# More filler matmuls before and between the transposes of the input, in an attention + expert kernel

### What is the reference?

```python
xn = _layernorm(x, axis=-1)            # x: (4, 1024, 128), float32
# attention: 16 heads of 64, causal, softmax((q k^T) * sqrt(64)) v, then linear_m1
# ffn: shared expert + top 3 of 31 routed experts (128 -> 128 -> 128, gelu), gates from softmax(xn @ Wr + br)
x = x + _L0_attn_ref(xn, query_mat, key_mat, value_mat, linear_m1) + _L0_ffn_ref(xn, ws1, bs1, ws2, bs2, We1, Be1, We2, Be2, Wr, br)
```

### What does the change do?

The first run of filler becomes 29 matmuls of 512 columns; it was 14 of 512 columns and 12 of 128. Between the two groups of transposes there are now 8 of 256 columns; there were 4 of 128. The 4 behind the second group stay.

```diff
             pe.wait_ge(mask_zeroed, 1)
-            keep_busy(14, BANK)
-            keep_busy(12, P)
+            keep_busy(29, BANK)
             pe.wait_ge(consts_made, 2)
             turn_x(0)
-            keep_busy(4, P)
+            keep_busy(8, 2 * P)
             turn_x(1)
             keep_busy(4, P)
             for kind in ("k0", "q", "k1"):
```

### What did one profiled run look like?

The page is one execution under the profiler, slowest core; times in us unless marked ns, Lnnn a source line. Parts: engine busy times, 40 slices in busy tenths (PEclk is TensorE's granted clock), DMA queues, the critical chain, the costliest instruction groups (busy, mean ns, idle before and its releaser), DMA issues.

```text
span 205.8 us, 3960 instructions; the slowest of 8 cores (199.2 to 205.8 us)
## 1 busy us (share of the span) xinstructions
PE 189.6 (92%) x1449; PEld 146.1 (71%) x1449; DVE 138.5 (67%) x354; ACT 134.5 (65%) x298; POOL 104.0 (51%) x131
## 2 busy tenths in 40 slices
PE   7499887699999999999999699999999999999891
PEld 2378665468768788787897478978787777777560
DVE  0746779968777762777656756568746788679642
ACT  2358564939957863878686657788767774885210
POOL 7354700598899470130077747235150689895400
PEclk9969999969999999999999889999999999999999
DMA  4700999901103233611343133221003110110001
GB/s 125 251 38 1 292 277 327 297 29 41 38 16 101 77 107 98 209 76 54 102 128 107 51 110 97 77 102 29 26 0 130 28 35 19 50 29 0 0 5 51
DMA packets 9171, 18.68 MB, mean 91 GB/s; under 512 B 1728, under 2 KB 3680, under 8 KB 8896
## 3 DMA queue, kind: packets, MB, share of 16 engines
q1 hardware_dynamic: 7136, 14.93, 22.7%
q0 software_dynamic: 1296, 3.02, 5.3%
q10 hardware_dynamic: 720, 0.48, 0.7%
HBM read 11.87 MB, written 6.55 MB: 90 GB/s over the span
## 4 chain that ended last, share of the span: by engine, by line
PE 82%; DVE 11%; DMA 3%; ACT 2%; issue 1%; POOL 0%; DVEq 0%
PE ring L663 18%; PE o_ps L685 17%; PE scores L650 15%; PE ring L754 6%; PE ring L767 5%; PE ring L617 3%; PE ring L612 3%; DMA x_sb<-x 3%; PE ring L741 2%; PE ring L613 2%; DVE w_raw L1181 2%; DVE probs L1026 2%; PE ring L626 2%; PE ring L628 1%; PE ring L627 1%; DVE turned L1035 1%
## 5 line engine op out<-in xcount | busy, mean ns | idle before, releaser
L506 POOL TENSOR_SCALAR probs<-probs,row_inv 128x1024 f32<-128x1024 f32 (+3 forms) x64 | 50.2, 797 | 47.0 <-DVE row_inv L1031 46.5
L1026 DVE CUSTOM_DVE_ANT_0 probs<-scores,mask 128x1024 f32<-128x1024 f32 (+3 forms) x64 | 50.6, 818 | 16.9 <-PE scores L650 16.4
L885 ACT ACTIVATE probs<-probs,neg_max 128x1024 f32<-128x1024 f32 (+3 forms) x64 | 52.7, 824 | 9.5 <-DVE neg_max L1026 9.5
L663 PE MATMUL ring<-ident,probs 128*128 128x128 f32 x320 | 44.2, 281 | 1.7 <-ACT turned L855 1.6
L663 PEld LDWEIGHTS ring<-ident,probs 128*128 128x128 f32 x320 | 35.9, 142 | 10.1 <-issue 3.9
L685 PE MATMUL o_ps<-turned,v_all 128*64 128x256 f32 (+1 forms) x384 | 38.1, 348 | 0.0
L650 PE MATMUL scores<-k_parts,q_parts 64*128 64x512 f32 (+1 forms) x288 | 35.2, 377 | 2.6 <-DVE neg_max L1026 2.6
L855 ACT ACTIVATE turned<-ring 128x512 f32<-128x512 f32 x40 | 23.0, 596 | 18.8 <-PE ring L663 15.2
L1035 DVE COPY turned<-ring 128x512 f32<-128x512 f32 x40 | 26.7, 684 | 10.9 <-PE ring L663 10.9
L650 PEld LDWEIGHTS scores<-k_parts,q_parts 64*128 64x128 f32 x288 | 24.9, 189 | 11.8 <-issue 6.7
L685 PEld LDWEIGHTS o_ps<-turned,v_all 128*64 128x64 f32 x384 | 23.9, 137 | 9.6 <-issue 2.7
(11 more groups left out here) (152 smaller groups left out, 260.2 us busy)
## 6 DMA issues: line engine op xcount, KB each, us to landing
w_ring<-w SPq DMA_DIRECT2D x7, 514.0 KB, 7.8
tokens<-xs SPq DMA_DIRECT2D x10, 256.0 KB, 2.8
xs<-w_ring SPq DMA_DIRECT2D x2, 1024.0 KB, 10.2
ys<-xn SPq DMA_DIRECT2D x7, 256.0 KB, 3.4
ys<-third_result SPq DMA_DIRECT2D x3, 256.0 KB, 2.0
xs<-w_ring SPq DMA_DIRECT2D x1, 640.0 KB, 12.0
w_raw<-wv SPq DMA_DIRECT2D x2, 256.0 KB, 6.9
w_raw<-wm SPq DMA_DIRECT2D x1, 512.0 KB, 4.6
```

The lines of the kernel that those rows point to most:

```text
L506: nc.gpsimd.tensor_scalar(at, at, row_inv[:, pair % 2, i:i + 1], 1.0, ALU.mult, ALU.mult).then_inc(scaled[s], 1)
L663: last = nc.tensor.transpose(bank(*key)[:, b * P:(b + 1) * P], probs_of(pair, s, h)[:, j * P:(j + 1) * P], ident[:, :])
L885: nc.scalar.activation(probs_of(pair, s, h), probs_of(pair, s, h), ACT.Exp, bias=neg_max[:, pair % 2, i:i + 1], scale=-1.0, accum_out=row_ ...
L1026: nc.vector.tensor_tensor_reduce(probs_of(pair, s, h), score_bank(s, h), mask[:, T - width:T], -1.0, -2 * NEG, ALU.add, ALU.min, neg_max[: ...
```

### How long did it take before?

| what | value |
|---|---|
| time, median of 3 (lowest to highest) | 205.18 us (205.12 to 205.64) |
| profiled execution, slowest core (core 2): its span, which is its own time | 205.8 us |
| TensorE busy on core 2 | 189.6 us, 92% of the span |
| share of the chain that ended last, core 2 | PE 82%, DVE 11%, DMA 3%, ACT 2% |

### What happened to the run time?

The kernel now needs 1.1% more time.

The kernel became slower: 207.33 us (median of 8 runs, 206.67 to 208.95) against 205.58 us (median of 8 runs, 205.12 to 206.35), a ratio of 1.0111 with a 95% interval of 1.008 to 1.0142. The forecast was 204.8 us, with a range that ended at 206.4 us.

What follows compares the result with a forecast made beforehand. TensorE was taken as the bound. Core 2 gained 1.26 us of clock against +0.1, core 3 lost 1.8, becoming slowest at 205.3 us, 0.5 under 205.8; off the median 204.7, stated as 204.8 us for later clock rises, range 203.6 to 206.4.

Steps and rivals of the forecast that it cites:

- the last one of the sum: Whole kernel: slowest core becomes core 3 at 205.3 us, 0.5 us under 205.8 us; taken off the median, 204.7 us.
- strongest way to slower: Input transposes: core 2's low clock was chance; filler only delays die 0's ready input by 1 to 2 us, giving 206.3 us.
- how long the filler takes: First run: fifteen more matmuls add 3.5 us, twelve short ones gone save about 0.7; ends near 9.5 us on core 2.
- a late start goes through to the first attention matmul: Input to attention: a core late at its first value matmul is about as late there (0.51 and 0.55 us).
- the time from the first to the second transposes becomes filler plus transposes once the input is ready: Between the transpose groups: filler takes 0.93 us beside some 0.35 us of transposes; core 2's second transposes start at 10.8 us.

### Why was the prediction wrong?

**The main cause.** The longer filler was still being issued when the normalised input was ready. The second group of input transposes, which gates everything behind it, started at 10.99 us instead of 9.68 us on average over the cores of one profiled execution each. TensorE is busy 92% of the span, and on core 3 the delay of 2.19 us was still 2.28 us at 113 us. The kernel took 207.33 us instead of 205.58 us. The long first run alone took 206.69 us against 205.61 us; the filler between the transposes alone 205.54 us; a first run of 20 matmuls, which ends about when the input is ready, 205.43 us. Making the input as late by other work, with the old filler, took 207.47 us against 205.04 us; adding the long first run to that took 207.48 us. So the later start costs, and the number of filler matmuls by itself does not.

The start is 1.31 us later and the time 1.75 us longer. The rest was not taken apart; stretches of low clock on the slowest core have a part in it. In three of the eight executions of the changed kernel (208.50, 208.81 and 208.95 us) core 3 took 206.8 to 207.2 us with a mean granted clock of 0.979; in the other five it had 0.987 to 0.997.

**The step that failed: which execution the sum stood for.** The failed step is the last one of the sum. The prediction took core 2, slowest at 205.8 us in the one profiled execution, let it win 1.26 us from a clock that no longer falls, found core 3 as the new slowest core at 205.3 us, and took that 0.5 us off the measured median. The parts nearly held: core 2 did keep its clock (4.81 instead of 6.13 us to the first value matmul), and core 3 was the slowest, at 205.0 us. But that execution was not a typical one. In the 8 executions of the changed kernel the reported time lies 1.70 to 1.81 us above the span of the slowest core; the table of the profile before, which calls the span of 205.8 us the execution's own time, is wrong in that. A span of 205.8 us would then be a time near 207.6 us, above all eight times of the kernel before (205.12 to 206.35 us). Its median of 205.58 us answers to a slowest span of about 203.8 us. The clock says the same: core 2 had a mean granted clock of 0.975 in that profile, while in the 36 undisturbed executions of the kernel before on two other chips no core was below 0.980. The early low clock of core 2 was a chance of that execution, so there was next to nothing to win, and the delay of the other cores was left. The prediction named this as its strongest way to slower, at 206.3 us, a size too small by 1.0 us.

**How the error could be seen beforehand.** The profiled span of 205.8 us lay above all three times then known (205.12 to 205.64 us), though a time can't be shorter than the slowest core's span: that execution was slower than the timed ones. The cores without an early low clock (203.5 and 203.6 us on the same die) were the ones to reckon with: 203.5 + 1.8 for core 3, and about 1.76 us beside the span, is 207.1 us, against 207.33 measured. The 1.76 us were read only from the later runs, and that the sum comes so near is partly luck: core 3's start moved by 2.19 us, not 1.8, and its span by 1.5.

**A term that was mis-sized: how long the filler takes.** The prediction counted the fifteen added matmuls at full clock and kept the time of the rise as it was, but for 0.1 us allowed for later rises on other cores. The first run was to end near 9.6 us on core 3 and the second transposes to start at 10.9 us; the first transposes, right behind the run, started at 9.97 us and the second at 11.28 us. The count was right, the pace was not. Filler of 512 columns takes 0.43 us each until the clock rises (on core 3 some 10.7 of the 29, up to 6.08 us) and 0.22 us after (the other 18.3 in 4.05 us, an estimate), and the rise came anywhere from 4.34 to 7.03 us on the cores of the two profiles. The short filler hid this, since it mostly ended before the input was ready; with 29 matmuls the time of each core's rise shows in its start. The page "TensorE: Matmul & The Clock Gate" of the Trainium skill (section "What's actually happening") says that "the default state is throttled, and activity releases the throttle"; the traces agree, with the first fillers at 0.43 us each and later ones at 0.22. The same page of the Trainium skill, section "What you observe", has the transition vary by 500 ns either way from run to run; here it differed by up to 2.7 us between cores of one execution, and the measurement decides.

**What was right.** That a late start goes through to the first attention matmul: the delay of core 3 was 2.19 us at the second transposes and 2.14 us there. That the time from the first to the second transposes becomes filler plus transposes once the input is ready: put at 1.28 us (0.93 and 0.35), measured 1.31 us. Without the long first run, that longer filler cost nothing.

**What is a second term.** A stretch of low clock near 40 us, worth about 1.3 us on a core that it strikes, came and went between kernels and cores. On core 3 a further one, at 113 to 117 us (granted clock 0.58), was there before and not after. With 36 matmuls first it struck no core in the profile, the mean granted clock over cores and runs was 0.9963 against 0.9924 before, and a start 3.0 us later than before cost 2.4 us of mean span, not 3.0. With the long first run alone it struck seven cores in the profile, the mean clock was 0.9892, and a start 0.7 us later cost 1.29 us of mean span: about half of that loss is the clock's, by the estimate that a missing 0.0032 of the clock over 202 us is 0.65 us. Whether a chosen start can spare it at will stays open.

### What carries over to other kernels?

Filler that keeps an engine warm stands in the queue ahead of the real work. Size it so that the work that gates the rest (here the second group of transposes) still waits for its input on every core, and count the filler at the slow pace up to the latest rise of the clock that the traces show (7.03 us here). Here 20 matmuls cost nothing that the runs could show, 29 alone cost 0.5%, and 29 with the longer filler between the transposes 1.1%. And before a profile's slowest core is put into a sum, hold its execution against the spread of the timed runs: a low clock that only one of eight cores had may be chance and no reserve.

### What did the runs show of the hardware?

- In the first microseconds the windows give a granted clock of 1.00 on every core, while filler of 512 columns comes each 0.43 us, the pace of 1.2 GHz, until 4.34 to 7.03 us. There the spacing of the matmuls tells the clock, and the window's number does not.
- With 2.14 to 3.04 us of idle time of TensorE ahead of the transposes, the late input brought the low clock (0.50) on 4 of 8 cores, and not in the order of the idle times: 2.14 and 2.32 us had it, 2.53 to 2.83 us had not. In the kernel before, 2.54 us had it on core 2 and 1.99 us on core 6 had not. With the same late input and 0.7 us of idle time at most, no core had it.
- The slower die is not always the same: in the kernel before, die 0's median was 203.6 us against 199.5 us in its profile; on the chip of four of the experiments, die 1's cores took 202.4 us on average and die 0's 199.5 us, with the same kernel. In the first profile the cores of die 0 had 1.6 to 2.8 us of idle time of TensorE waiting for ScalarE's copies of turned probabilities, which the cores of die 1 did not have. With the long first run alone, on the chip whose die 1 is slower, it was the cores of die 1 that had them (1.5 to 2.6 us), and those of die 0 did not. The cause was not tried.
